# Reordered input loads and an earlier projection bias in a fused pre-norm attention and FFN layer

## The diff under test

Three things move, and nothing is computed otherwise.

- SyncE asks for x(1) only after Wq has landed, and for x(2) directly behind the bias, after Wv has landed; x(3) still waits for Wproj.
- TensorE's two `bproj` jobs and VectorE's two sums into `bpb` move from step 11 of chunk 0 to step 8. The wait for Wproj goes with them.
- GpSimd adds the bias to chunk 1 after chunk 2 instead of before it; `resid1` counts the additions in the new order.

```diff
             for i in range(TPC):
                 load_x(0, i)
             sp.dma_start(col[:, :], d_col).then_inc(m_col, 16)
+            sp.wait_ge(m_wq, 16)
             for i in range(TPC):
                 load_x(1, i)
             sp.wait_ge(m_wv, 16)
             sp.dma_start(bpb[:, :], d_bproj.unsqueeze(0).broadcast_to([128, C])).then_inc(m_sm, 16)
+            for i in range(TPC):
+                load_x(2, i)
             sp.wait_ge(m_wp, 16)
-            for c in (2, 3):
-                for i in range(TPC):
-                    load_x(c, i)
+            for i in range(TPC):
+                load_x(3, i)
...
             pool.wait_ge(m_bpd, 2)
-            for c in range(2):
-                for i in range(TPC):
-                    add_bias(c, i)
+            for i in range(TPC):
+                add_bias(0, i)
             for n in range(NIDX):
                 far_values(TPC * n)
                 far_values(TPC * n + 1)
                 if n + 2 < NIDX:
                     for i in range(TPC):
                         add_bias(n + 2, i)
+                if n == 0:
+                    for i in range(TPC):
+                        add_bias(1, i)
...
-                    dve.wait_ge(m_xb, 4 * t + 4)
+                    dve.wait_ge(m_xb, 4 * {2: 4, 3: 5, 4: 2, 5: 3}.get(t, t) + 4)
...
-                    if s == 11 and n == 0:
+                    if s == 8 and n == 0:
                         dve.wait_ge(m_sm, 16)
                         for g in range(2):
                             dve.wait_ge(m_bp, g + 1)
...
+                    if s == 8 and n == 0:
+                        pe.wait_ge(m_wp, 16)
+                        pe.wait_ge(m_bvt, 1)
+                        bproj(0)
+                        bproj(1)
                     if s == 11:
-                        if n == 0:
-                            pe.wait_ge(m_wp, 16)
-                            pe.wait_ge(m_bvt, 1)
-                            bproj(0)
-                            bproj(1)
                         if nxt:
                             far_scores(TPC * (n + 1))
```

## What the kernel has to compute

```python
def attn(x):                       # x already normalized
    q, k, v = split_heads(x @ W_qkv + b_qkv)            # 16 heads of 64
    a = where(fenwick_mask(T), q @ k.T * 64**-0.5, -inf)
    return merge_heads(softmax(a) @ v) @ W_proj + b_proj

def ffn(x):                        # x already normalized
    s = x @ Win + bin_                                   # 64 features
    h = relu(s[..., None] * W1 + b1)                     # 16 hidden each
    return (sum(h * W2, -1) + b2) @ Wout + bout

x = x + attn(layernorm(x))
y = x + ffn(layernorm(x))
```

## Baseline

| | before |
|---|---|
| time, median of 3 runs | 734.1 us (733.41 to 734.64) |
| the profiled execution: its own time | 738.23 us |
| span of its slowest core | 736.7 us |
| spans of all 8 cores | 726.1 to 736.7 us |
| PE (TensorE matmul) busy | 648.7 us, 88% |
| DVE (VectorE) busy | 509.3 us, 69% |
| ACT (ScalarE) busy | 375.8 us, 51% |
| POOL (GpSimd) busy | 340.2 us, 46% |
| chain that ended last | PE 53%, DVE 24%, issue 11%, ACT 7%, DMA 3% |

### Its profile

How to read it: one execution, slowest core, us unless ns; L and a number is a source line. 1 busy time by engine, 2 the same in 40 slices (tenths; PEclk the granted TensorE clock), 3 DMA queues, 4 the chain that set the end, 5 groups by cost and what they waited for, 6 DMA issues and landing times.

```text
span 736.7 us, 17627 instructions; the slowest of 8 cores (726.1 to 736.7 us)
## 1 busy us (share of the span) xinstructions
PE 648.7 (88%) x5628; PEld 447.4 (61%) x5628; DVE 509.3 (69%) x858; ACT 375.8 (51%) x865; POOL 340.2 (46%) x477
## 2 busy tenths in 40 slices
PE   1699679999999999999999999999999999996753
PEld 0584356676757676666757575767676675763421
DVE  4401667776778978888776677677788888776551
ACT  1344235656564655656564656455465656462512
POOL 3000291624255786757580404244265759666500
PEclk9999699999999999999999999999999999996775
DMA  9999341342534242333524343524343352414122
GB/s 180 163 164 166 89 59 30 69 120 44 145 58 144 44 130 60 89 113 45 142 47 144 59 144 59 137 51 114 74 79 110 45 144 58 88 30 87 30 85 71
DMA packets 112471, 68.33 MB, mean 93 GB/s; under 512 B 99775, under 2 KB 99903, under 8 KB 112384
## 3 DMA queue, kind: packets, MB, share of 16 engines
q1 hardware_dynamic: 106656, 58.24, 33.9%
q0 software_dynamic: 5728, 8.98, 8.3%
HBM read 35.29 MB, written 16.78 MB: 71 GB/s over the span
## 4 chain that ended last, share of the span: by engine, by line
PE 53%; DVE 24%; issue 11%; ACT 7%; DMA 3%; DVEq 1%; ACTq 0%; SPq 0%
PE p_job L719 19%; PE p_job L810 11%; PE p_job L735 8%; PE p_sc L750 4%; DVE s_obuf L424 4%; DVE s_bs L368 3%; PE p_o L770 3%; ACT s_pm L591 3%; DVE s_x L433 3%; DVE s_pm L414 2%; DVE s_ebuf L406 2%; DVE s_qZ L393 2%; DVE s_bs L436 2%; DMA s_oT<-s_obuf 2%; PE p_job L828 2%
## 5 line engine op out<-in xcount | busy, mean ns | idle before, releaser
L341 POOL TENSOR_TENSOR s_tmp<-s_vaug,s_sct 128x264 bf16<-128x264 bf16 x272 | 176.7, 683 | 199.8 <-PE p_o L801 199.8
L719 PE MATMUL p_job<-s_xT,s_wqkv 128*128 128x256 bf16 x2048 | 244.0, 274 | 6.8 <-ACT s_qT L564 4.7
L414 DVE TENSOR_TENSOR s_pm<-s_pm,s_mask 128x512 bf16<-128x512 bf16 (+1 forms) x256 | 144.8, 566 | 121.7 <-ACT s_pm L591 119.3
L719 PEld LDWEIGHTS p_job<-s_xT,s_wqkv 128*128 128x128 bf16 x2048 | 195.3, 98 | 34.2 <-issue 11.1
L591 ACT ACTIVATE s_pm<-p_sc 128x512 bf16<-128x512 f32 (+1 forms) x256 | 148.2, 581 | 74.7 <-PE p_o L770 50.8
L328 POOL TENSOR_TENSOR s_x<-s_x,s_bpb 128x256 f32<-128x256 f32 x128 | 102.5, 835 | 157.5 <-DVE s_bpb L518 79.5
L810 PE MATMUL p_job<-s_wproj,s_oT 128*128 128x512 bf16 x512 | 126.0, 391 | 6.3 <-DMA s_oT<-s_obuf 6.3
L735 PE MATMUL p_job<-s_wqkv,s_xT 128*128 128x512 bf16 x512 | 119.7, 379 | 0.0
L770 PE MATMUL p_o<-s_vaug,s_pm 128*128 128x66 bf16 x992 | 73.3, 195 | 33.1 <-DVE s_obuf L424 27.4
L750 PE MATMUL p_sc<-s_qZ,s_kT 128*128 128x256 bf16 x496 | 98.3, 279 | 1.9 <-ACT s_pm L591 1.9
L770 PEld LDWEIGHTS p_o<-s_vaug,s_pm 128*128 128x128 bf16 x992 | 63.0, 99 | 53.9 <-issue 46.4
(11 more groups left out here) (59 smaller groups left out, 486.3 us busy)
## 6 DMA issues: line engine op xcount, KB each, us to landing
s_x<-x SPq DMA_DIRECT2D x32, 512.0 KB, 4.5
y<-s_x SPq DMA_DIRECT2D x32, 512.0 KB, 2.9
s_wqkv<-wqkv POOLq DMA_DIRECT2D x3, 2048.0 KB, 35.4
s_wproj<-wproj POOLq DMA_DIRECT2D x1, 2048.0 KB, 62.9
s_xT<-s_xn SPq DMA_TRANSPOSE x60, 3.1
s_bpb<-bproj SPq DMA_DIRECT2D x1, 512.0 KB, 9.9
s_oT<-s_obuf SPq DMA_TRANSPOSE x32, 3.1
s_win<-win POOLq DMA_DIRECT2D x1, 256.0 KB, 63.2
```

Of the source, the lines that this page charges most:

```text
L341: pool.tensor_mul(tmp[:, j * VA_W + w0:j * VA_W + w0 + 4 * SLOT], vaug[:, v0 + w0:v0 + w0 + 4 * SLOT], view(sct, (t % TPC) * 48 + j * 16 + ...
L414: dve.tensor_tensor(pm[:, p0:p0 + w], pm[:, p0:p0 + w], mask[:, 0:w], OP.min).then_inc(m_mask)
L719: t = pe.matmul(b[:, k * CH:(k + 1) * CH], wqkv[:, w:w + 128], xT[:, x0:x0 + CH], start=(k == 0 and d == 0), stop=(k == 1 and d == NDC - 1))
```

## Expected

TensorE, nearly always busy once Q starts, was taken as the bound, so a later first Q matmul shifts the end. +8.8 us for Q less 1.5 us credit gave +7.3 us: 741.4 us, range 737 to 746.

## Measured

The edit cost 1.6% of the run time.

| | after |
|---|---|
| time, median of 4 runs | 746.88 us (745.08 to 749.81) |
| the kernel before beside it, median of 4 runs | 734.37 us |
| ratio to before, 95% interval | 1.0159 (1.012 to 1.0199), that is 11.7 us (8.8 to 14.6) |
| the profiled execution: its own time | 746.4 us |
| span of its slowest core (all 8: 739.1 to 744.9 us) | 744.9 us |

A forecast was written before the change was run, and what follows sets the result against it.

The forecast's parts named there:

- Main cause: In the prologue, x(1), requested only once Wq has landed, comes later and starts the first Q matmul 8.8 us later.
- Program order: In the prologue, TensorE's program still has chunk 1's transposes ahead of Q, so Q waits for x(1); no separate size.
- the Q delay: In the prologue, the first Q matmul starts near 35.5 us, 8.8 us later, shifting the end by about as much.
- The last step: In the prologue, 5.0 us from the statistics of chunk 1's second tile to the first Q matmul.
- the two DMA terms: Prologue loads: Wq lands near 20.5 us, then x(1) takes 9 to 10 us and is there at 30.
- First term: Prologue: Wq lands near 20.5 us, with half of the about 11 us put down to x(0) and x(1) gone.
- Second term: Prologue: x(1), requested after Wq lands and competing with Wk, takes 9 to 10 us and is there at 30.
- The credit: Chunk 0: bproj in step 8 partly fills TensorE's 4.47 us wait for normalized output; with earlier x(2), 1.5 us gained.
- The way to no loss: x(1) lands in 5 us, Q starts near 31 (+4), bproj fills the gap (-4.5): 733.6 us; same 0.06, faster 0.04.

## Review

### Why the prediction was right in kind and too small

- **Main cause, as predicted.** The loss is the load of x(1) held back until Wq has landed. With that wait taken out of the changed kernel it took 733.8 us (0.9979 of the kernel before, 0.9961 to 0.9996); with that wait alone put into the kernel before it took 748.11 us (1.0159, 1.0085 to 1.0232), as much as the whole change (1.0159, 1.012 to 1.0199). The first Q matmul moves from 26.70 to 39.67 us in the profiled executions, 13.0 us, and the steady part keeps most of that distance: the ninth tile's output is 11.6 us late in the mean of the cores, the 24th's 11.1.
- **Program order, as predicted.** TensorE has chunk 1's transposes ahead of Q, so Q of chunk 0, with its weights and its input there at 22.6 us, waits for a chunk that it doesn't read. With chunk 0's Q moved ahead of those transposes it ran from 22.87 us, and the kernel took 742.56 us, 4.3 us less than the changed one.
- **What failed: the size of the Q delay, 8.8 us forecast and 13.0 measured.** With it the kernel took 746.88 us, not the 741.4 forecast, and lies above the range of 737 to 746. The prediction had Wq at 20.5 us, x(1) at 30 and Q at 35.5; they came at 22.5, 34.6 and 39.67. The last step, 5.0 us from the second tile's statistics to Q, was exact (34.69 to 39.67), though the sum itself leaves 5.5 for it (30 to 35.5); the two DMA terms were not.
- **First term: Wq, 2.0 us too early.** The prediction took the distance between two weight landings, 12.6 us, for the whole cost of a weight load, put the other 11 of Wq's 23.7 us down to x(0) and x(1), and expected half of that back. But with Wk asked for only after x(1) had landed, on an idle queue, with only its own queue's requests behind it, Wk too took 19.1 us (15.8 to 19.4 on the eight cores); 12.6 is the distance of landings in a queue that is already running. So the two chunks of x cost Wq about 4.6 us on the slowest cores (23.7 - 19.1), a rough estimate, since Wk's landing differs by more than 3 us between cores, and taking x(1) away gave 3.5 (23.7 to 20.2).
- **Second term: x(1), more than 2 us too short.** The prediction gave its load 9 to 10 us, a middle of landings between 5.0 and 12.9 us that came under unlike conditions. The trace of before had the nearer rows: x(1)'s own two tiles, beside Wq and x(0), took 10.1 and 12.9 us, and the 5.0 was a tile of x(0):

```profile
DMA to landing us min/median/max: 10.1/11.5/12.9
```

In the kernel after, beside Wk, x(1)'s two tiles took 8.6 and 11.6 us, and the second was requested 0.4 us after the first. With Wk held back until x(1) had landed they took 4.5 and 5.4 us, and the kernel 739.76 us. So about 6 us of the 13.0 are x(1) sharing the DMA engines with Wk. The Trainium skill ("DMA: Bandwidth & Descriptors", section "Queues, rings and completion order") says that each DMA engine takes turns between the queues that have work for it, packet by packet. The trace agrees that the two queues share (11.6 us beside Wk, 5.4 alone); the turns themselves no run here shows.

- **The credit, 1.5 us, was right in size, but not for the reason given.** bproj in step 8, the earlier x(2) and the new order of the bias additions, without the wait for Wq, gave 1.5 us (0.3 to 2.9). The prediction looked for it in the gap in which TensorE waits for the first normalized output, of which it expected most to move behind bproj. All of it did: the wait was 4.47 us ahead of bproj in the kernel before and is 4.80 us behind it after. What went away is another wait of TensorE in the same steps, for the probabilities that VectorE masks: 4.3 to 4.4 us on every core with bproj in step 11, 0.4 to 0.5 with bproj in step 8, whether or not x(1) waits for Wq. That points at bproj's place; none of the three parts was tried alone. That the size agrees is partly luck.
- **The sum closes with the measured terms.** 13.0 - 1.5 = 11.5 us, against 11.7 (8.8 to 14.6) by the ratio of the times. In the kernel with Wk held back Q starts 6.8 us later than before; 6.8 - 1.5 = 5.3 us, against 4.4 (2.9 to 5.9).
- **The way to no loss** that the prediction named needed x(1) to land in 5 us and bproj to vanish in TensorE's gap. The first happens only with Wk out of the way, and even then the kernel is 0.6% slower than before; the second didn't happen.

### What to carry to other kernels

When a request is moved behind another load, price it with the landing that the trace shows under the traffic of that moment, not with a middle over all landings, and see what the next engine in program order can still do without it. The bandwidth that the move gives back is not the bytes at the queue's pace: here 1 MB out of the way brought Wq 3.5 us forward and put x(1) 12 us behind Wq (34.6 against 22.5). Before the change nobody waited for x(1): its second tile landed at 15.9 us, and VectorE came to its statistics at 21.74, after its own start-up work. Nor did the 3.5 us that it cost Wq matter, since Wq landed at 26.0, still ahead of the first Q matmul at 26.70. Such a load is not worth delaying.

### What the runs showed of the hardware

- The first weight load on GpSimd's idle queue takes longer than one in a running queue. Asked for at 28.74 us, Wk left the DMA engines at a share of 0.00 and 0.12 until 32 us and landed after 19.1 us (15.8 to 19.4 on the eight cores); in the kernel before, Wk landed 12.6 us after Wq. The late start is 3.3 us of the difference; what makes the rest is not shown.
- x(1) moves in about half the time without a weight load beside it: 4.5 and 5.4 us instead of 8.6 and 11.6, with 193 and 332 GB/s from 24 to 28 us of x alone, against 181 and 253 GB/s from 24 to 32 us for x and Wk together.
- The granted clock fell to 0.50 (1.2 GHz) in 6.5 us of idle in the kernel with chunk 0's Q moved ahead, and the first 24 matmuls of 256 columns behind that gap took 414 ns in the mean, where they take 273 at 1.00. In the kernel after, TensorE idled 23.44 us, and the profile shows 1.00 behind it. But its first record of the clock is the rise at 42.7 us, and what lies before is counted as 1.00 for want of a record. The matmuls tell otherwise: the first 16 of Q took 400 ns in the mean and started 213 ns apart, as they do at 0.50, and from 42.9 us on 109 ns apart. In the kernel before, on its slowest core, only the first five matmuls of Q started that far apart. Q with K took 29.57 us against 28.61, so the end of K moved by about 1 us more than the start of Q. Matmuls of the kernel after from 39.9 to 42.8 us, then of the one with Q ahead from 41 to 46 us (count, busy time, mean ns), then two stretches of the kernel after:

```profile
L723 PE MATMUL p_job<-s_xT,s_wqkv 128*128 128x256 bf16 x16 | 3.4, 400 | 0.0
...
L724 PE MATMUL p_job<-s_xT,s_wqkv 128*128 128x256 bf16 x24 | 5.2, 414 | 1.3 <-ACT s_xT L557 1.3
```

```profile
40.00:41.00 1.00, 1.00 (x7) 1.00 1.09 160
...
44.00:46.00 2.00, 2.00 (x21) 1.00 1.07 167
```
